# Layer-one bias and gate columns folded into the weights, be2 shift from bf16 parts, angle sign folded, instruction lists reordered

## The edit

- The bias of layer one goes into the weights: x transposed is stored with 1 added, and each centred weight gets a term from the column sums and the bias (`first_sums` on TensorE, `first_shift` and `first_center` on VectorE, `first_means` on ScalarE). The bf16 bias matmul of layer one is gone. ScalarE no longer centres layer one's weights.
- Layer one has six tiles in a run instead of four: 260 columns (expert 2 and the four gate columns), 256 (expert 3) and 512 (experts 0 and 1), for each half of the tokens. The gate's own matmuls and its separate bias are gone; VectorE copies the scores from the tile, in two copies.
- The routing weights are split on GpSimd into three bf16 parts (`split_weights`), transposed as 36 bf16 columns, and multiplied with bf16 parts of be2.
- The sign of the angle is folded into the copy of the imaginary part; `half_turns` is gone, and the first operation of `phase` has one tensor operand less. Angles are counted in quarters of a turn.
- The keep-busy matmuls are 174 instead of 189, the PSUM banks are given out anew, and the lists of all engines and the order of the loads are changed. Only the start of the new lists is shown.

```diff
-        def gate_scores(pe, r):
-            if r == 0:
-                pe.wait_ge(gate_loaded, 16 * 2)
-            pe.wait_ge(S["xT"], r + 1)
-            for j in range(2):
-                for k in range(KT):
-                    m = pe.matmul(bank_of("gate", r)[:, j * E:(j + 1) * E], xT[r % 2][:, k * PT + j * P:k * PT + (j + 1) * P], gw[:, k, :],
-                                  start=j == 0 and k == 0, stop=j == 1 and k == KT - 1, skip_group_check=True)
-            m.then_inc(S["gate"], 1)
-
         def layer1(pe, r, n):
 
-            j, eh = n // 2, n % 2
+            j, t = divmod(n, 3)
             if n == 0:
                 pe.wait_ge(S["xT"], r + 1)
             if r == 0:
-                pe.wait_ge(w_ready[0][eh], 2 * KT)
-            bank, at = bank_of("l1", r, n), slice(eh * BANK, (eh + 1) * BANK)
+                pe.wait_ge(w1_ready[t], READY[t])
+            first, end = TILE_COLS[t]
             for k in range(KT):
                 tok = slice(k * PT + j * P, k * PT + (j + 1) * P)
-                pe.matmul(bank[:], xT[r % 2][:, tok], w1[:, k, at], start=k == 0, stop=False, skip_group_check=True)
+                m = pe.matmul(bank_of("l1", r, n)[:, 0:end - first], xT[r % 2][:, tok], w1[:, k, first:end], start=k == 0,
+                              stop=k == KT - 1, skip_group_check=True)
+            m.then_inc(S["l1"], 1)
+
+        def weights_transpose(pe, r):
+
+            pe.wait_ge(S["wsplit"], (r + 1) * N_SPLIT)
+            for j in range(2):
+                m = pe.matmul(bank_of("wtr", r)[0:9 * E, j * P:(j + 1) * P], wsp[r % 2][:, j].rearrange("p b w e -> p (b w e)"),
+                              ident16[:], start=j == 0, stop=j == 1, skip_group_check=True)
+            m.then_inc(S["wtr"], 1)
+
+        def shift(pe, r):
+
             if r == 0:
-                pe.wait_ge(bias_loaded, 16 * 3)
-            pe.matmul(bank[:], ones[:], bias[:, 0, 2 * eh:2 * eh + 2, :].rearrange("r e f -> r (e f)"),
-                      start=False, stop=True, skip_group_check=True).then_inc(S["l1"], 1)
-
-        def weights_transpose(pe, r):
-            pe.wait_ge(S["route"], (r + 1) * N_ROUTE)
-            for j in range(2):
-                m = pe.transpose(bank_of("wtr", r)[0:E, j * P:(j + 1) * P], wgt[r % 3][:, j, :], ident[:])
-            m.then_inc(S["wtr"], 1)
-
-        def shift(pe, r):
-
-            if r == 0:
-                pe.wait_ge(be2_loaded, 16)
+                pe.wait_ge(be2_loaded, 16 * 3)
             pe.wait_ge(S["wev"], r + 1)
             for j in range(2):
-                m = pe.matmul(bank_of("shift", r)[:, j * D:(j + 1) * D], wT[:, j * P:(j + 1) * P], be2s[:],
+                m = pe.matmul(bank_of("shift", r)[:, j * D:(j + 1) * D], wT[:, j * P:(j + 1) * P], be2x[:],
                               start=(j == 0), stop=(j == 1), skip_group_check=True)
             m.then_inc(S["rmm"], 1)
...
-            rc = route_chain(dve, r, 0)
-            dve.wait_ge(S["gate"], r + 1)
-            rc.link(dve.tensor_tensor(sc[:], bank_of("gate", r)[:, 0:2 * E].rearrange("p (j e) -> p j e", j=2),
-                                      gb[:].unsqueeze(1).to_broadcast([P, 2, E]), ALU.add))
+        def scores(dve, r, j):
+
+            rc = route_chain(dve, r, j)
+            dve.wait_ge(S["sq"], 2 * E * r + E * j + 1)
+            copied = dve.tensor_copy(sc[:, j], bank_of("l1", r, 3 * j)[:, D:D + E])
+            if j == 0:
+                rc.done(copied)
+            else:
+                rc.link(copied)
 
...
         def x_copy(act, r):
             act.wait_ge(S["xtr"], r + 1)
-            after(act, S["l1"], 4 * (r - 1))
-            after(act, S["gate"], r - 1)
-            act.activation(xT[r % 2][:], bank_of("x", r)[:], ACT.Copy).then_inc(S["xT"], 1)
+            after(act, S["l1"], 6 * (r - 1))
+            act.activation(xT[r % 2][:], bank_of("x", r)[:], ACT.Copy, bias=1.0).then_inc(S["xT"], 1)
 
         def weights_copy(act, r):
             act.wait_ge(S["wtr"], r + 1)
-            act.activation(wT[:], bank_of("wtr", r)[0:E, 0:PT], ACT.Copy).then_inc(S["wev"], 1)
+            if r == 0:
+                act.wait_ge(consts, N_CONSTS)
+            act.activation(wT[0:9 * E, :], bank_of("wtr", r)[0:9 * E, 0:PT], ACT.Copy).then_inc(S["wev"], 1)
 
...
         def left(dve, b):
 
             dve.wait_ge(A["ar_sq"], 2 * b + 2)
-            dve.tensor_scalar(flip[b % 2], scan_bank("ar", b)[:], 0.0, -2.0 / math.pi, ALU.is_lt, ALU.mult).then_inc(A["flip"], 1)
+            dve.tensor_scalar(flip[b % 2], scan_bank("ar", b)[:], 0.0, 2.0, ALU.is_lt, ALU.mult).then_inc(A["flip"], 1)
 
         def copy_im(dve, b):
-            dve.wait_ge(A["p_ai"], b + 1)
+            dve.wait_ge(A["flip"], b + 1)
+            dve.wait_ge(A["ai_sq"], b + 1)
             if b >= 2:
                 dve.wait_ge(ratio_done[b - 2], 1)
-            dve.tensor_copy(im[b % 2], scan_bank("ai", b)[:]).then_inc(A["im"], 1)
+            dve.scalar_tensor_tensor(im[b % 2], flip[b % 2], 1.0, scan_bank("ai", b)[:], ALU.subtract, ALU.mult)\
+               .then_inc(A["im"], 1)
 
...
         def phase(dve, b):
 
             s, c = b % 2, Chain(dve, A["turn"], 4, b)
-            dve.wait_ge(half_done[b], 1)
             dve.wait_ge(A["angle"], b + 1)
-            c.link(dve.scalar_tensor_tensor(sqa[s], flip[s], 1.0 / math.pi, sqa[s], ALU.add, ALU.mult))
+            dve.wait_ge(A["flip"], b + 1)
+            c.link(dve.tensor_scalar(sqa[s], sqa[s], -4.0 / math.pi, None, ALU.mult))
             after(dve, A["turned"], b)
...
-                m = dve.tensor_tensor_scan(phi[s][:, at], sqa[s][:, at], kvc[s][:, at], start, ALU.add, ALU.add)
+                m = dve.tensor_tensor_scan(phi[s][:, at], sqa[s][:, at], flip[s][:, at], start, ALU.add, ALU.add)
...
-            act.activation(sn[s], phi[s], ACT.Sin, scale=TWO_PI).then_inc(A["sin"], 1)
+            act.activation(sn[s], phi[s], ACT.Sin, scale=TWO_PI / 4).then_inc(A["sin"], 1)
             act.activation(cs[s], phi[s], ACT.Abs).then_inc(A["fabs"], 1)
             act.wait_ge(A["fabs"], b + 1)
-            act.activation(cs[s], cs[s], ACT.Sin, scale=-TWO_PI, bias=halfpi[:]).then_inc(A["cos"], 1)
+            act.activation(cs[s], cs[s], ACT.Sin, scale=-TWO_PI / 4, bias=halfpi[:]).then_inc(A["cos"], 1)
 
...
-        def half_turns(eng, b):
-
-            eng.wait_ge(A["flip"], b + 1)
-            after(eng, A["state"], b - 1)
-            eng.tensor_scalar(kvc[b % 2], flip[b % 2], 0.0, 0.5, ALU.is_lt, ALU.mult).then_inc(half_done[b], 1)
-
-
+
+
+        def split_weights(pool, r):
+
+            c = Chain(pool, S["wsplit"], N_SPLIT, r)
+            pool.wait_ge(S["route"], (r + 1) * N_ROUTE)
+            if r >= 2:
+                pool.wait_ge(S["wtr"], r - 1)
+            w = wgt[r % 3][:]
+            for i in range(3):
+                to = wsp[r % 2][:, :, :, i, :]
+                m = pool.tensor_scalar(to, (w if i == 0 else wrest[:]).unsqueeze(2).to_broadcast([P, 2, 3, E]), 1.0, 0.0,
+                                       ALU.mult, ALU.add)
+                if i < 2:
+                    c.link(m)
+                    c.link(pool.tensor_tensor(wrest[:], w if i == 0 else wrest[:], to[:, :, 0, :], ALU.subtract))
+                else:
+                    c.done(m)
+            c.end()
+
+        def first_sums(pe, t):
+
+            first, end = TILE_COLS[t]
+            pe.wait_ge(consts, N_CONSTS)
+            pe.wait_ge(c1_loaded, 16 * 3)
+            pe.wait_ge(w1_loaded[t], 16 * (2 if t != 1 else 1))
+            at = bank_of("prep", t)[:, 0:end - first]
+            pe.matmul(at, unit[:], c1[:, first:end], start=True, stop=False, skip_group_check=True)
+            for k in range(KT):
+                m = pe.matmul(at, part[:], w1[:, k, first:end], start=False, stop=k == KT - 1, skip_group_check=True)
+            m.then_inc(w1_summed[t], 1)
+
+        def first_means(act, t, e):
+
+            act.wait_ge(w1_loaded[t], 16 * (2 if t != 1 else 1))
+            for k in range(KT):
+                act.activation(junk[:, 4 * k + e], w1[:, k, cols1(t, e)], ACT.Copy, scale=-1.0 / D,
+                               accum_out=wmeans[:, 0, e // 2, k * 2 + e % 2:k * 2 + e % 2 + 1]).then_inc(w1_means[t], 1)
+
+        def first_shift(dve, t):
+
+            c, n = Chain(dve, w1_shift[t], 2, 0), len(FIRST_TILES[t])
+            e0 = FIRST_TILES[t][0]
+            dve.wait_ge(w1_summed[t], 1)
+            sums = bank_of("prep", t)[:, 0:n * D].rearrange("p (e f) -> p e f", e=n)
+            c.link(dve.tensor_reduce(csum[:, e0:e0 + n], sums, AXX, ALU.add))
+            dve.wait_ge(w1_means[t], n * KT)
+            mean = wmeans[:, 0].rearrange("p h (k e) -> p k h e", k=KT)[:, :, e0 // 2, e0 % 2:e0 % 2 + n]
+            c.link(dve.scalar_tensor_tensor(shift1[:, :, e0:e0 + n], csum[:, e0:e0 + n].unsqueeze(1).to_broadcast([P, KT, n]),
+                                            -1.0 / D, mean, ALU.mult, ALU.add))
+            c.end()
+
```

(267 more changed lines are left out.)

492 lines of the change are left out of this document (232 added, 260 removed), and 22 rows, old and new, of the table AT.

## The program it belongs to

```python
x = x + 0.5 * ffn(layernorm(x), gate_W, gate_b, W1, b1, g1, be1, W2, b2, g2, be2)
x = x + attn(layernorm(x), gamma, wq, wk, wv, wa, wg, wo)
x = x + 0.5 * ffn(layernorm(x), ...)            # the same weights again; x is (4, 1024, 256)

def ffn(x, ...):                                # 4 experts, the best 2 of each token
    xf = x.reshape(B * N, D)
    topk_scores, topk_idx = top_k(xf @ gate_W + gate_b, 2)
    weights = softmax(topk_scores)
    def expert(w1, bb1, gg1, bbe1, w2, bb2, gg2, bbe2):
        h = relu(_layernorm(xf @ w1 + bb1, gg1, bbe1))
        return _layernorm(h @ w2 + bb2, gg2, bbe2)
    out = sum(weights[..., None] * expert_outputs[topk_idx])
    return out + xf

def attn(x, ...):                               # q, k, v, a, g are products of the scaled x
    magnitude = sigmoid(abs(a_complex)); phase = angle(a_complex)
    a_complex = complex(magnitude * cos(phase), magnitude * sin(phase))
    y = associative_scan(a_j * y_i + k * v)     # along the sequence
    return (q * real(y) * silu(g)) @ wo
```

## Where the time went without the edit

| | |
|---|---|
| median of 3 runs | 205.05 us (203.53 to 205.06) |
| the profiled execution | 205.23 us, span of its slowest core 203.5 us |
| spans of the eight cores | 199.0 to 203.5 us |
| busy, share of the span | TensorE 93%, its weight loads 68%, VectorE 63%, ScalarE 74%, GpSimd 32% |
| chain that ended last | TensorE 71%, VectorE 11%, ScalarE 7%, issue 6%, GpSimd 3% |
| 189 matmuls of zeros (keep-busy) | 24.2 us of TensorE's busy time |

### Profiler output for the unedited kernel

The page is one execution under the profiler, slowest core; times in us unless marked ns, Lnnn a source line. Parts: engine busy times, 40 slices in busy tenths (PEclk is TensorE's granted clock), DMA queues, the critical chain, the costliest instruction groups (busy, mean ns, idle before and its releaser), DMA issues.

```text
span 203.5 us, 3026 instructions; the slowest of 8 cores (199.0 to 203.5 us)
## 1 busy us (share of the span) xinstructions
PE 189.5 (93%) x922; PEld 138.7 (68%) x922; DVE 127.8 (63%) x315; ACT 149.9 (74%) x453; POOL 65.1 (32%) x89
## 2 busy tenths in 40 slices
PE   5999999999999999999989999969789898999990
PEld 3864558567985767888858888758564676566870
DVE  0677744354179575486895597997498546176085
ACT  2488995998677989999895959902389844879562
POOL 8800000001704402698556600901300700018800
PEclk9999999999999999999997999999999999999698
DMA  5659940000000000000000000000000000000001
GB/s 134 181 148 192 290 151 0 0 0 3 0 0 2 0 3 2 0 2 3 0 2 0 0 0 3 0 0 0 0 5 0 0 0 2 3 0 3 23 31 46
DMA packets 6631, 6.25 MB, mean 31 GB/s; under 512 B 1058, under 2 KB 6488, under 8 KB 6616
## 3 DMA queue, kind: packets, MB, share of 16 engines
q1 hardware_dynamic: 6504, 6.05, 11.0%
q10 hardware_dynamic: 16, 0.01, 0.1%
q0 software_dynamic: 96, 0.01, 0.0%
HBM read 5.53 MB, written 0.52 MB: 30 GB/s over the span
## 4 chain that ended last, share of the span: by engine, by line
PE 71%; DVE 11%; ACT 7%; issue 6%; POOL 3%; DVEq 0%; POOLq 0%; ACTq 0%
PE bank L322 19%; PE bank L276 17%; PE bank L556 9%; PE bank L234 6%; PE bank L306 5%; PE bank L294 3%; PE bank L317 2%; PE bank L279 2%; PE bank L583 2%; DVE kvb L654 2%; PE bank L262 2%; DVE kvc L654 2%; DVE phi L632 1%; PE bank L252 1%; DVE shared L412 1%
## 5 line engine op out<-in xcount | busy, mean ns | idle before, releaser
L322 PE MATMUL bank<-w,hT 128*128 128x256 f32 x192 | 46.1, 384 | 0.0
L276 PE MATMUL bank<-w,xT 128*128 128x512 f32 x96 | 45.5, 596 | 0.4 <-ACT w L853 0.4
L480 ACT ACTIVATE junk<-bank 128x256 bf16<-128x256 f32 x96 | 35.8, 384 | 11.2 <-PE bank L322 9.0
L322 PEld LDWEIGHTS bank<-w,hT 128*128 128x128 f32 x192 | 37.2, 194 | 6.4
L528 POOL TENSOR_TENSOR shared<-shared,alpha 128x256 f32<-128x256 f32 x7 | 4.3, 614 | 76.4 <-DVE shared L412 40.7
L276 PEld LDWEIGHTS bank<-w,xT 128*128 128x128 f32 x96 | 17.4, 190 | 15.7 <-issue 14.6
L234 PE MATMUL bank<-zeros 128*128 128x256 bf16 x189 | 24.2, 290 | 2.2 <-POOL zeros L937 2.2
L504 ACT ACTIVATE hT<-bank,cols 128x256 f32<-128x256 f32 x48 | 23.7, 569 | 2.9 <-PE bank L306 2.9
L412 DVE TENSOR_TENSOR shared<-bank,g2b 128x512 f32<-128x512 f32 x24 | 16.3, 686 | 14.8 <-ACT junk L480 14.5
L234 PEld LDWEIGHTS bank<-zeros 128*128 128x128 bf16 x189 | 19.6, 104 | 6.4 <-POOL zeros L937 2.2
L480 ACT ACTIVATION_READ_ACCUMULATOR junk<-bank 128x1 f32 x96 | 20.1, 209 | 0.0
(11 more groups left out here) (154 smaller groups left out, 335.6 us busy)
## 6 DMA issues: line engine op xcount, KB each, us to landing
w<-in_L_ffn_W SPq DMA_DIRECT2D x8, 256.0 KB, 4.8
x<-in_x SPq DMA_DIRECT2D x4, 256.0 KB, 7.1
g2b<-in_L_ffn_g SPq DMA_DIRECT2D x1, 512.0 KB, 8.9
out_x<-x SPq DMA_DIRECT2D x4, 128.0 KB, 1.7
w_ar<-in_L_attn_wa SPq DMA_DIRECT2D x1, 256.0 KB, 9.8
w_ai<-in_L_attn_wa SPq DMA_DIRECT2D x1, 256.0 KB, 9.2
w_k<-in_L_attn_wk SPq DMA_DIRECT2D x1, 256.0 KB, 8.7
w_v<-in_L_attn_wv SPq DMA_DIRECT2D x1, 256.0 KB, 8.2
```

The source lines that it names most:

```text
L276: pe.matmul(bank[:], xT[r % 2][:, tok], w1[:, k, at], start=k == 0, stop=False, skip_group_check=True)
L322: m = pe.matmul(bank[:, (e % 2) * D:(e % 2 + 1) * D], hT[r % 2][:, e, tok], w2[:, h, e * D:(e + 1) * D], start=False, stop=e % 2 == 1 and ...
L480: act.activation(junk[:, to + e, :], bank[:, e * D:(e + 1) * D], ACT.Square, accum_out=sums[:, e:e + 1]).then_inc(signal, 1)
```

## Measured

New time over old: 0.9635, so faster.

| | before | after |
|---|---|---|
| median | 205.06 us (203.53 to 205.28, 4 runs) | 197.13 us (197.00 to 197.79, 4 runs) |
| ratio after / before, of the means | | 0.9635, 95% interval 0.9584 to 0.9687 |
| span of the slowest core, profiled | 203.5 us (core 3) | 195.3 us (core 2) |
| spans of all cores, profiled | 199.0 to 203.5 us | 189.1 to 195.3 us |

A forecast was written before the change was run, and what follows sets the result against it. TensorE was taken to bound both feed-forward stages; 10 - 2.5 - 1.5 + 3.5 + 0.5 = 10 us less gave 195 us, and 1 us kept back for the new order gave 196.0 us, range 191 to 202.

The forecast's parts named there:

- Work taken out: Feed-forward runs: bias matmuls 0.88 us, gate 0.79 us and be2 shift 0.84 us less, about 2.5 us a run.
- What of it arrives in the first four runs: First feed-forward stage: 10 us spared over four runs, less 2.5 us taken off for ScalarE.
- ScalarE as the next bound: Towards the end of stage one: ScalarE, busy 17.88 and 19.24 of 20 us, becomes the bound; 2.5 us taken off.
- The tail of the attention: Latency-bound attention tail: effect of the new order unknown, so 1 us of the gain kept back.
- The last two runs: Last stage: 3.5 of 5 us counted, as the chain still runs through transposes, activations and two latency-bound ends.
- The start: Before layer one: waiting for column sums and VectorE's centring of the weights in eight passes makes it 1.5 us longer.
- The angle: Attention: first operation of the phase takes 0.44 instead of 0.70 us on two blocks of the chain, 0.5 us less.
- The way named for a slower time: Blocks 1 and 2, start: table loads, ScalarE waits, lower clock eat the gain, 207 us; chance 0.05 slower by over 1%.

The follow-up runs named there:

- run 4: Not a follow-up: the feed-forward pass over 256 tokens, first of the last two, whose statistics start at 145.63 us before (core 3) and 142.40 us after (core 2).

## Looking back

### Why the prediction was right, and which of its steps missed

The main cause of the measured gain, 205.06 to 197.13 us, is that TensorE has some 2.5 us less to do in each of the six feed-forward runs (a run is one pass over 256 tokens), in stages that TensorE bounds; the four runs before the attention's tail came down by 5.9 us and the last two by 3.3 us. With 2.2 us a run put back as additions of zeros, the new kernel took 207.94 us, 10.8 us more for 13 us of work. With 1.7 us a run taken out of the old kernel in its old order (layer one's bias and the be2 terms left out), it took 196.8 us, 8.4 us less for 10.3 us of work; 6.0 us of these are the spared work itself, and the rest is clock that the slowest cores no longer lose. Two smaller gains stand beside it: 3.2 us in the tail of the attention and 3.5 us of lost clock. A late start takes 6.0 us back, and a late load 1.6 us.

The prediction was 196.0 us, 9 us less than before, and the median is 1.1 us from it. That it came so close is in part luck, as its errors nearly cancel. For the slowest cores of the two profiles (core 3 before, core 2 after), in us:

| stretch | predicted | measured | of the measured |
|---|---|---|---|
| start, to the first matmul of layer one | +1.5 | +6.0 | |
| runs 0 to 3, to the third product with w_ai | -7.5 | -4.3 | -5.9, and +1.6 for a late load |
| tail of the attention, to the statistics of run 4 | +0.75 | -4.9 | -3.2, and -1.7 for clock lost before |
| the last two runs | -3.75 | -5.0 | -3.3, and -1.7 for clock lost before |
| together | -9.0 | -8.2 | span 203.5 to 195.3 |

- Work taken out: right in each part. The bias matmuls (0.22 us each) and the gate's (0.79 us a run) are gone, and the be2 shift fell from 1.06 to 0.22 us, as estimated from a bf16 bias matmul of the same number of columns. The Trainium skill's page "TensorE: Matmul & The Clock Gate", in its section "Wait — 56ns, not 53.3ns?", gives N divided by 2.4 GHz plus about 2.5 ns from one bf16 matmul to the next at the high clock, 215.7 ns at 512 columns, and the trace agrees with 0.22 us.
- What of it arrives in the first four runs: too high. The prediction took 10 us off and gave 2.5 us to ScalarE as the next bound, 7.5 us. Where no load held it up this part went from 93.2 to 87.3 us, 5.9 us. It now also holds 2.6 us of other TensorE work, one more product with w_v and eight matmuls of zeros; so 7.4 us of work came off and 1.5 us of them did not arrive. ScalarE as the next bound showed plainly when work was taken out in the old order: 19.4 us busy of 20, with TensorE at 19.6 and then 19.0.
- The tail of the attention: missed. The prediction gave it about 0.25 us for the angle and kept 1 us back for the new order. It took 37.8 us before and 34.6 us after on an undisturbed core. It kept its 37.7 us when feed-forward work was taken out in the old order, and took 34.4 us when work was put back in the new one. So the 3.2 us come with the new lists or the changed angle. Part may be a shift and no gain, as one product with w_q (1.7 us) moved from the tail into the stretch behind it. What the new order is worth by itself was not run.
- The last two runs: right in size. It counted 3.5 us and 0.25 us for the angle; they went from 56.1 to 52.8 us, 3.3 us.
- The start: wrong. The prediction charged 1.5 us for the column sums and the centring on VectorE. Layer one began at 18.86 instead of 12.90 us on the slowest cores, 6.0 us later. On seven of eight cores TensorE ran the first two of three groups of column sums at 1.2 GHz, after 13 matmuls of zeros. On the one core that ran them at 2.4 GHz layer one began at 14.45 us, 2.2 us later than before (12.30 us), so the charge was low at the high clock too. With 28 matmuls of zeros, begun 2 us earlier, the sums ran at 2.4 GHz on seven cores, layer one began near 15 us there, and the kernel took 194.43 us.
- Behind the late start stood the load of the fourth block of x, in a queue behind transfers that wait for late bias means. The prediction did not look at it. Moved ahead alone it left the median at 197.2 us; together with the early matmuls the kernel took 191.86 us. So low clock and late load cost 5.3 us of the median.
- The kernel before: missed. The prediction took its 205 us as work. 3.5 us of the slowest core's 203.5 us were two stretches at a low granted clock, near 106 us after a gap of 0.88 us on TensorE, and near 188 us after no gap; cores without them spanned 199.0 to 199.5 us. The new kernel fills the first gap and shows neither stretch; whether the one brought the other was not run. This gain was not counted.
- The angle: its first operation went from 0.70 to 0.44 us on the chain, on the two blocks of the chain as forecast; it was not run by itself.

The way named for a slower time was a late start, one more pair of table loads and new waits on ScalarE, and a lower granted clock. The start was late, through the low clock, and the table loads rose from 12 to 14 (1.28 us each on ScalarE). No loss from new waits shows in the sum: the attention's tail became shorter, and the spared work was larger than the loss at the start.

### What to carry to other kernels

Where TensorE is busy without a gap, most of the work taken off it comes back as time, but the share depends on the next bound: 11.4 of 13.1 us put back in the new order came through, and 6.0 of 10.3 us taken out in the old order, where ScalarE was nearly full. Price a replaced matmul by its streamed columns and its passes in the rows. When work moves to the start of a kernel, price it at TensorE's low clock, and follow every new wait in a load queue down to the last load behind it. Cut both kernels at the same event before crediting a gain to a cause: a sum that comes out right can hide a stretch that gained for another reason. Compare the cores of one execution before explaining a time of the slowest: a spread of 4 to 6 us between cores that do the same work is a loss with a cause of its own, and it may hide or fake the effect of a change.

### What the runs showed of the hardware

- TensorE's rate at the start differs from core to core with the same program: in one execution of the new kernel 14 matmuls of zeros (256 columns, bf16) took 1.69 us on one core at 10 us, and 2.91 us on another at 13 us; on the other six they took 1.99 to 3.07 us. The Trainium skill, "TensorE: Matmul & The Clock Gate", section "What's actually happening", says that the moment at which the clock rises varies by 0.5 us either way, with where the first matmul happens to fall. The first matmul started at 3.2 us on every core here, and the rise came before 6.8 us on one core and between 14 and 16 us on the other seven: the spread is far larger, and the measurement decides.
- On the slow cores the rate stayed low through 6 us of fp32 column sums that filled TensorE, and rose only during or right after the next matmuls of zeros, between 14 and 16 us.
- The granted clock of the windows says 1.00 for those first 16 us, too; the doubled durations show the low clock, the column does not. Inside a kernel the column does show it: 0.66 in the 5 us in which eight matmuls took 3.68 instead of 1.99 us.
- A gap of 0.88 us on TensorE was followed by such a low stretch on three cores and by none on five with the same gap. On two of the three a second stretch came near 188 us with no gap ahead of it, so a short gap is neither enough nor needed.
- Two late starts in series leave exact marks: 17.3 us from the late load's statistics to the attention's on all eight cores of one kernel, 43.8 us from layer one to them on all eight of another. Such a constant tells which of two waits rules.
